# Two transformer layers on eight cores: the tiles of all four layer norms transposed by DMA

## The diff under test

The transposes of the four norms leave TensorE and their copies ScalarE. SyncE issues for each tile one DMA from SBUF to SBUF with transpose=True, which counts up one of two semaphores when it has landed. What waited for the transposes (the write to a normed buffer) and what waited for the copies (the projections) waits for these. The items take no PSUM bank any more. In a0 SyncE now walks the list of items, since it issues transposes and weight loads in turn, and six of the eight loads of x are issued by GpSimd behind the first weights. The last two transfers of a norm are waited for by SyncE at the end of its stage.

```diff
     ap: object
-    tp: object
-    ev: object
+    tr: object
     mv: object
     rstd: object
     st6: object
 
 
 def norm_state(nc, es, p):
-    sems = [es.enter_context(nc.semaphore(p + s)) for s in ("st", "rs", "ap", "tp", "ev")]
+    sems = [es.enter_context(nc.semaphore(p + s)) for s in ("st", "rs", "ap")]
+    sems.append([es.enter_context(nc.semaphore(f"{p}tr{i}")) for i in range(2)])
     mv = es.enter_context(nc.sbuf_tensor(p + "mv", [128, NT, 2], F32))
...
     if k >= 2:
-        v.wait_ge(N.tp, k - 1)
+        norm_turned(v, N, k - 2)
     v.tensor_scalar(lsc[:, k % 2, :], xs[:, ti, :], N.mv[:, ti, 0:1], N.rstd[:, ti:ti + 1],
                     ALU.subtract, ALU.mult).then_inc(N.ap, 1)
 
 
-def norm_pe_transpose(t, N, lsc, ident, tp, k):
-    t.wait_ge(N.ap, k + 1)
-    for j in range(ND):
-        mm = t.transpose(tp[:, j, :], lsc[:, k % 2, 128 * j:128 * (j + 1)], ident[:, :])
-    mm.then_inc(N.tp, 1)
-
-
-def norm_act_evac(s, N, lnT, tp, k, ti):
-    s.wait_ge(N.tp, k + 1)
-    s.activation(lnT[:, :, 128 * ti:128 * (ti + 1)], tp, AF.Copy).then_inc(N.ev, 1)
-
-
-def as_tiles(bank):
-
-    return bank.bitcast(BF16).rearrange("p (j c) -> p j c", j=ND)
-
+def norm_turn(sp, N, lsc, lnT, k, ti):
+    sp.wait_ge(N.ap, k + 1)
+    sp.dma_start(lnT[:, :, 128 * ti:128 * (ti + 1)], lsc[:, k % 2, :], transpose=True).then_inc(N.tr[k % 2], 16)
+
+
+def norm_turned(e, N, k):
+    e.wait_ge(N.tr[k % 2], 16 * (k // 2 + 1))
 
...
                         g.dma_start(cr[:, :], cr_d).then_inc(cstm, 16)
+                for x in range(2, 8):
+                    if x in (2, 4):
+                        g.wait_ge(l_v[x // 2 - 1], 16)
+                    g.dma_start(xs[:, 2 * x:2 * x + 2, :],
+                                x_in[256 * x:256 * (x + 1), :].rearrange("(n pp) m -> pp n m", pp=128)
+                                ).then_inc(l_x[x], 16)
                 g.wait_ge(l_x[7], 16)
...
                 sp.dma_start(qb[:, :], qb_d).then_inc(cstd, 16)
-                for g in range(8):
-                    if g in (2, 4):
-                        sp.wait_ge(l_v[g // 2 - 1], 16)
+                for g in range(2):
                     sp.dma_start(xs[:, 2 * g:2 * g + 2, :],
                                  x_in[256 * g:256 * (g + 1), :].rearrange("(n pp) m -> pp n m", pp=128)
                                  ).then_inc(l_x[g], 16)
-                for i in range(64):
+
+                def load(i):
                     if i >= 2:
                         sp.wait_ge(s_ws, i - 1)
                     sp.dma_start(wst[i % 2][:, :],
                                  w_d[i // 32][:, 1024 * (i % 32):1024 * (i % 32 + 1)]).then_inc(l_w[i % 2], 16)
 
+                for it in order:
+                    if it[0] == "L":
+                        norm_turn(sp, N1, lsc, lnT, it[1], it[1])
+                        if it[1] in (6, 7):
+                            load(it[1] - 6)
+                    elif it[0] == "A" and it[1] + 2 < 64:
+                        load(it[1] + 2)
+                    elif it[0] == "Q":
+                        norm_turn(sp, N2, lsn, lnT, it[1], it[1])
+                for k in (NT - 2, NT - 1):
+                    norm_turned(sp, N2, k)
+
             @blk.tensor
             def _(t):
                 t.wait_ge(cst, 1)
                 for it in order:
-                    if it[0] == "L":
-                        n = bank[it]
-                        bank_free(t, n)
-                        norm_pe_transpose(t, N1, lsc, ident, as_tiles(pj[:, n % 2, :]), it[1])
-                    elif it[0] == "P":
+                    if it[0] == "P":
                         _, s, i = it
                         c, o, n = s // 2, s % 2, bank[it]
                         bank_free(t, n)
                         if i == 0:
-                            t.wait_ge(N1.ev, 4 * c + 4)
+                            norm_turned(t, N1, 4 * c + 2)
+                            norm_turned(t, N1, 4 * c + 3)
                             t.wait_ge(l_qk[o], 16)
...
                         norm_act_rstd(s, N1, it[1], it[1], 1)
-                    elif it[0] == "L":
-                        n = bank[it]
-                        norm_act_evac(s, N1, lnT, as_tiles(pj[:, n % 2, :]), it[1], it[1])
                     elif it[0] == "S":
...
             ring.append(("D", dno[it]))
-        elif it[0] == "Q":
-            ring.append(it)
     slot = {x: n for n, x in enumerate(ring)}
...
                     sp.wait_ge(s_st[i], 16 * (F0_BG // 2))
+                for it in order:
+                    if it[0] == "Q":
+                        norm_turn(sp, N, lsc, lnT, it[1], it[1])
+                for k in (NT - 2, NT - 1):
+                    norm_turned(sp, N, k)
 
...
                             mm.then_inc((s_g, s_u)[x], 1)
-                    elif it[0] == "Q":
-                        k = slot[it]
-                        release(t, k - 4)
-                        norm_pe_transpose(t, N, lsc, ident, as_tiles(R[:, k % 4, 0:512]), it[1])
                     elif it[0] == "D":
...
     for it in order:
-        if it[0] in "PWQ" or it[0] == "A" and it[2] == 0:
+        if it[0] in "PW" or it[0] == "A" and it[2] == 0:
             banked[it] = len(banked)
     for pr in range(8):
         banked[("A", pr, 1)] = banked[("A", pr, 2)] = banked[("A", pr, 0)]
     signalled = {it: n for n, it in enumerate(it for it in order if it[0] in ("P", "W"))}
     users = sorted({n: it for it, n in banked.items() if it[0] != "A" or it[2] == 2}.items())
     users = [it for _, it in users]
-    by = ["n" if it[0] == "Q" else "q" if it[:2] == ("P", "q") else "p" for it in users]
+    by = ["q" if it[:2] == ("P", "q") else "p" for it in users]
     freed = [(x, by[:n + 1].count(x)) for n, x in enumerate(by)]
...
                         if k >= 2:
-                            g.wait_ge(N.tp, k - 1)
+                            norm_turned(g, N, k - 2)
                         g.tensor_scalar(q1c[:, k % 2, :], lx[k % 3].bitcast(I32)[:, :], am[:, ti:ti + 1],
...
                              ).then_inc(l_t1[0], 16)
+                for it in order:
+                    if it[0] == "Q":
+                        norm_turn(sp, N, q1c, q1T, it[1], it[1])
+                for k in (NT - 2, NT - 1):
+                    norm_turned(sp, N, k)
 
...
```

More of the change, by code:

```diff
@@ L189, in emit_l0attn @@
     rows, units, order = a0_order()
-    users = [it for it in order if it[0] in "LPWQKZ"]
+    users = [it for it in order if it[0] in "PWKZ"]
     bank = {it: n for n, it in enumerate(users)}
@@ L252, in bank_free @@
                 it = users[n - 2]
-                t.wait_ge({"L": N1.ev, "P": s_pe, "W": s_we, "Q": N2.ev, "K": s_ke, "Z": s_ze}[it[0]],
+                t.wait_ge({"P": s_pe, "W": s_we, "K": s_ke, "Z": s_ze}[it[0]],
                           turn[it] + 1)
@@ L463, in _ @@
                         mm.then_inc(s_wp, 1)
-                    elif it[0] == "Q":
-                        n = bank[it]
-                        bank_free(t, n)
-                        norm_pe_transpose(t, N2, lsn, ident, as_tiles(pj[:, n % 2, :]), it[1])
             @blk.scalar
@@ L515, in _ @@
                         norm_act_rstd(s, N2, it[1], it[1], 1)
-                    elif it[0] == "Q":
-                        n = bank[it]
-                        norm_act_evac(s, N2, lnT, as_tiles(pj[:, n % 2, :]), it[1], it[1])
             @blk.vector
@@ L735, in release @@
             kind, n = ring[k]
-            e.wait_ge({"G": s_si, "U": s_mu, "D": s_de, "Q": N.ev}[kind], n + 1)
+            e.wait_ge({"G": s_si, "U": s_mu, "D": s_de}[kind], n + 1)
         with nc.Block() as blk:
@@ L836, in _ @@
                         norm_act_rstd(s, N, it[1], it[1], 1)
-                    elif it[0] == "Q":
-                        k = slot[it]
-                        norm_act_evac(s, N, lnT, as_tiles(R[:, k % 4, 0:512]), it[1], it[1])
             @blk.vector
@@ L1024, in pj_out @@
             x, cnt = freed[n]
-            e.wait_ge({"p": s_pe, "q": s_qe, "n": N.ev}[x], cnt)
+            e.wait_ge({"p": s_pe, "q": s_qe}[x], cnt)
         def y_done(e, pr, m):
@@ L1225, in _ @@
                         mm.then_inc(s_pj, 1)
[L1226 to L1230, removed]
             @blk.scalar
@@ L1299, in _ @@
                                      bias=nb[:, ti:ti + 1]).then_inc(s_xh, 1)
-                    elif it[0] == "Q":
-                        k = ti = it[1]
-                        norm_act_evac(s, N, q1T, as_tiles(pj[:, banked[it] % 2, :]), k, ti)
             @blk.vector
```

## The program it belongs to

```
x = x + linear_attention(layernorm(x))     # 16 heads, Taylor features of q and k, causal
x = x + W_down(silu(W_gate n) * (W_up n))  # n = layernorm(x), int32 weights, hidden 3072
x = x + block_attention(layernorm(x))      # 16 heads, windows of 3 blocks of 64, 2 global blocks
x = x + bitlinear(silu(conv3(bitlinear(layernorm(x)))))   # 4096 hidden, ternary weights
# layernorm(x) = (x - mean) / sqrt(var + 1e-5), over the 1024 columns
# bitlinear quantizes its input by row (absmax to 127) and its weight to -1, 0, 1
```

## Where the time went without the edit

| what | value |
|---|---|
| time, 3 executions | 2054.84 us median (2052.51, 2054.84, 2273.65) |
| profiled execution | span 2059.4 us, slowest of 8 cores (2041.5 to 2059.4) |
| busy | PE 1801.3 us (87%), DVE 1194.5 (58%), ACT 963.2 (47%), POOL 107.4 (5%) |
| a0, f0, a1, g1: first matmuls at | 14.2, 469.0, 982.2, 1578.2 us |
| first projection (L335) starts | 22.3 us |
| last tile of f0 | normed 978.65 to 979.46, transposed 979.60 to 980.61, copied 980.71 to 981.73; next stage's first matmul 982.19 |
| last tile of a0 | normed 465.78 to 466.59, copied by 468.52; next stage 468.98 |
| f0, one tile of the second half | 5.6 us |

### Profiler output for the unedited kernel

How to read it: one execution, slowest core, us unless ns; L and a number is a source line. 1 busy time by engine, 2 the same in 40 slices (tenths; PEclk the granted TensorE clock), 3 DMA queues, 4 the chain that set the end, 5 groups by cost and what they waited for, 6 DMA issues and landing times. The chain is left out here.

```text
span 2059.4 us, 33323 instructions; the slowest of 8 cores (2041.5 to 2059.4 us)
## 1 busy us (share of the span) xinstructions
PE 1801.3 (87%) x11490; PEld 837.0 (41%) x11490; DVE 1194.5 (58%) x2101; ACT 963.2 (47%) x1917; POOL 107.4 (5%) x179
## 2 busy tenths in 40 slices
PE   5787798879999999999887777667797999969999
PEld 2333333334444444444344444334343444434444
DVE  3566777783553243156366656666596788865342
ACT  2444555551110011122176667777584788853231
POOL 1000000000000000000000000000362000000000
PEclk9697889999999999999999889988798999989999
DMA  9303336318884094300010001000103322233331
GB/s 218 71 22 93 113 114 155 114 61 195 224 232 137 0 214 134 62 1 1 3 31 11 12 12 32 12 2 12 32 1 114 103 72 72 81 114 123 123 105 59
DMA packets 65346, 169.08 MB, mean 82 GB/s; under 512 B 4640, under 2 KB 37536, under 8 KB 58400
## 3 DMA queue, kind: packets, MB, share of 16 engines
q1 hardware_dynamic: 58496, 134.31, 20.7%
q0 software_dynamic: 6688, 32.64, 9.4%
HBM read 166.01 MB, written 33.55 MB: 97 GB/s over the span
## 5 line engine op out<-in xcount | busy, mean ns | idle before, releaser
L796 PE MATMUL f0R<-lnT,wgu 128*128 128x512 bf16 x1536 | 334.4, 381 | 1.6 <-PEq L256 1.6
L1524 PE MATMUL g1hp<-q1T,t 128*128 128x512 bf16 x1024 | 226.1, 382 | 7.0 <-DVE g1a L1647 5.5
L1560 PE MATMUL g1hp<-g1t,q1T 128*128 128x512 fp8e4 x1024 | 223.3, 381 | 4.1 <-ACT q1T L1604 4.1
L796 PEld LDWEIGHTS f0R<-lnT,wgu 128*128 128x128 bf16 x1536 | 150.8, 98 | 184.4 <-issue 5.1
L831 ACT ACTIVATE f0si<-f0R 128x1024 bf16<-128x1024 f32 x48 | 49.2, 1026 | 358.2 <-PE f0R L796 358.2
L1279 ACT ACTIVATE a1pt<-a1T 128x768 bf16<-128x768 bf16 (+2 forms) x152 | 118.2, 785 | 84.7 <-PE a1T L1159 77.6
L857 DVE TENSOR_TENSOR f0hT<-f0si,f0R 128x1024 bf16<-128x1024 bf16 x48 | 58.6, 1220 | 167.2 <-PE f0R L796 166.9
L1524 PEld LDWEIGHTS g1hp<-q1T,t 128*128 128x128 fp8e4 x1024 | 98.6, 98 | 134.3 <-issue 21.9
L1560 PEld LDWEIGHTS g1hp<-g1t,q1T 128*128 128x128 bf16 x1024 | 100.5, 98 | 126.3 <-issue 7.1
L1090 PE MATMUL a1pj<-lnT,wqk 128*128 128x512 bf16 x512 | 145.2, 437 | 1.6 <-PEq L738 1.6
L495 ACT ACTIVATE a0bq<-a0S,a0qb 128x1024 bf16<-128x1024 f32 (+3 forms) x128 | 97.1, 791 | 59.3 <-PE a0S L399 59.0
(11 more groups left out here) (225 smaller groups left out, 2996.5 us busy)
## 6 DMA issues: line engine op xcount, KB each, us to landing
a0wst<-g1w_d SPq DMA_DIRECT2D x64, 512.0 KB, 3.9
f0wst<-g1w_d SPq DMA_DIRECT2D x32, 1024.0 KB, 6.7
hs_scr<-g1hsp SPq DMA_DIRECT2D x32, 512.0 KB, 3.2
q1T<-hs_scr SPq DMA_DIRECT2D x7, 2048.0 KB, 9.0
wgu<-f0wgu_d POOLq DMA_DIRECT2D x24, 512.0 KB, 6.9
xs<-x SPq DMA_DIRECT2D x8, 1024.0 KB, 12.3
t_scr<-f0wt SPq DMA_DIRECT2D x32, 256.0 KB, 3.8
xo<-xs SPq DMA_DIRECT2D x16, 512.0 KB, 8.9
```

The lines of the kernel that those rows point to most:

```text
L796: mm = t.matmul(R[:, k % 4, 512 * n2:512 * (n2 + 1)], wgu[:, cc % 3, x, j, :], lnT[:, j, t0 + 512 * n2:t0 + 512 * (n2 + 1)], start=(j == 0 ...
L1524: mm = t.matmul(hc[:, c % 2, 512 * n4:512 * (n4 + 1)], t1[:, c, j, :], q1T[:, j, 512 * n4:512 * (n4 + 1)], start=(j == 0), stop=(j == ND - 1))
L1560: mm = t.matmul(hp[:, dslot[ti % 4], 512 * n2:512 * (n2 + 1)], hsq[:, e % 2, c, 128 * tc:128 * (tc + 1)], t2[:, c, 512 * n2:512 * (n2 + 1) ...
```

## Expected

It took TensorE and its hand-overs with the two vector engines to bound the kernel where the change acts. Minus 9, 8 and 18, plus 7.5 and 6, gave about minus 21 us, hence 2035 us, range 2015 to 2095.

## Timing with the edit

Run time went up by 1.9%.

The changed kernel takes 2092.17 us (median; the lowest 2091.96) against 2054.97 us: ratio 1.0188, 95% interval 1.0171 to 1.0205. It is slower, by 37 us. (Ratios here, and the medians given in the experiments, leave out executions in which a die was disturbed, as the 2221.78 us one.)

The account below looks back on a forecast made before the run.

Parts of the forecast that it names:

- the 6 us at the start: Start of the kernel: third and fourth tile wait for buffers released by the first two transfers, DMA engines full; plus 6 us.
- The 9 us in the feed-forward stage: Second half of the first feed-forward block: transposes of 14 of 16 tiles leave the stream of matmuls; minus about 9 us.
- The 8 us at the end of the second attention: End of the second attention: transposes leave TensorE, with VectorE limiting the gain to some 8 us.
- The 18 us in the first attention: First attention: 28 tiles' transposes, 20 us busy and some bank waits, leave a stage with slack; minus 18 us.
- The 2.5 us at each stage end: Three stage ends: DMA latency of 4 to 5 us replaces about 2.3 us; plus 2.5 us each, 7.5 in all.
- The rival: Three stages: transfers of 8 us a tile set the pace; plus 100 us, 2150 us; slower by over 2% given 0.25.

## Afterwards

### Why the prediction was wrong

The prediction said 2035 us, faster by 1%: 35 us of TensorE's and ScalarE's work taken off the path, against 7.5 us of latency at three stage ends and 6 us at the start. Measured: 2092 against 2055 us, ratio 1.0188, slower. That 2092 still lies inside the stated range of 2015 to 2095 us is no merit of the sum: it had the wrong direction, and the case it named on the slow side, slow transfers in three stages, did not come.

**The step that failed most: the 6 us at the start.** That VectorE would wait there for its two buffers, while the DMA engines were full, was foreseen; the size was not. It rested on 4 to 5 us for a transposing DMA of 256 KB, queueing included, a value taken from ordinary transfers elsewhere in the kernel. The start grew by 34.7 us, from 21.6 to 56.3 us. A transposing DMA moves its tile in 256-byte packets, and where GpSimd's loads were under way one of these moved for each one of 3.9 KB (1298 against 1300 packets in 15 us). The first tile's took 26 us, the second's 36.3 us, and with two buffers the third and fourth tile waited behind them. This is the main cause of the slower kernel: with these four tiles back on TensorE, all else as changed, the ratio was 1.0027 (0.9988 to 1.0065) and the first projection came at 20.9 us. With the loads of weights and x held until the four had landed, each transfer took 3.0 to 3.2 us, the first projection came at 29.4 us and the kernel took 2067.8 us; with only x held, at 40.0 us and 2075.2 us. The rest of the kernel did not make up for a late start: in these three kernels the start came 35.4, 26.9 and 16.3 us earlier than in the changed kernel, and the end 32.2, 24.3 and 16.9 us. That the loads are what slows the four is shown by this; that it is by turns between two queues is read from the packet counts and was not tested apart.

**The 9 us in the feed-forward stage: right in kind, 6 to 7 us in size.** The pace of a tile in its second half went from 5.6 to 5.2 us, and the stage from 513.1 to 507.3 us, where 9 less 2.5 for its end was forecast; its end cost 1 us:

```profile
945.42 0.81 DVE L74 TENSOR_SCALAR f0lsc<-xs,f0nmv,f0nrstd 128x1024 bf16<-128x1024 f32 x1 [0.83 <-ACT f0nrstd L67]
950.61 0.81 DVE L74 TENSOR_SCALAR f0lsc<-xs,f0nmv,f0nrstd 128x1024 bf16<-128x1024 f32 x1 [0.83 <-ACT f0nrstd L67]
955.78 0.81 DVE L74 TENSOR_SCALAR f0lsc<-xs,f0nmv,f0nrstd 128x1024 bf16<-128x1024 f32 x1 [0.83 <-ACT f0nrstd L67]
```

There TensorE was busy 75.7 of 81 us before, so work taken out of TensorE was time.

**The 8 us at the end of the second attention: not there.** The pace of a tile stayed as it was: 6.5 us for most of the 16 and 5.6 us for some of the last, before and after. Where it is 6.5 us, VectorE is busy 29.4 of 32 us in both kernels, though TensorE is relieved (core 0, before and after; us, then busy us of PE, PEld, DVE, ACT and POOL, granted clock, DMA share, GB/s):

```profile
1486.00:1518.00 32.00, 29.43 (x232) 13.82 (x227) 29.41 (x65) 26.87 (x73) 20.00 (x26) 1.00 0.01 2
```

```profile
1520.00:1552.00 32.00, 27.17 (x197) 12.19 (x200) 29.39 (x65) 21.72 (x68) 20.10 (x25) 1.00 0.26 42
```

The last tiles, in the timeline of the changed kernel:

```profile
1591.15 1.12 POOL L1054 TENSOR_SCALAR a1q1c<-a1lx,a1am 128x1024 bf16<-128x1024 int32 x1 [4.44 <-DVE a1lx L1400]
1596.70 1.12 POOL L1054 TENSOR_SCALAR a1q1c<-a1lx,a1am 128x1024 bf16<-128x1024 int32 x1 [4.44 <-DVE a1lx L1400]
1602.26 1.12 POOL L1054 TENSOR_SCALAR a1q1c<-a1lx,a1am 128x1024 bf16<-128x1024 int32 x1 [4.44 <-DVE a1lx L1400]
```

GpSimd waits for VectorE each time. VectorE's instructions for such a tile take 5.2 us of the 5.56 (1.28 for the residual, 1.28 and 0.21 for the statistics, 1.22 for the maximum, 0.75 to quantize, and 0.15, 0.15, 0.16). The prediction saw VectorE close behind and still counted 8 us. Against that, the stage as a whole took 602.4 us in place of 592.4, with 141.7 us of TensorE at 1.2 GHz in place of 121.4; 6.7 of the 10 us stand ahead of the first tile of this norm (503.6 in place of 496.9 us). With the last norm alone on the DMA the stage took 589.7 us, so its own change does not cost this by itself; what lowers the clock there is not settled.

**The 18 us in the first attention: at most 3 us.** Past its first projection it took 442.0 us in place of 444.7, and 442.5 us in kernels in which it was not changed. Up to the first tile that VectorE norms for the next stage it did gain: 268.6 us in place of 277.0 (275.1 at the least in kernels in which it was not changed). From this tile on, where the second norm's transposes had been, it took 173.0 in place of 167.3 us, with 44.7 us at 1.2 GHz in place of 19.7; of these 5.7 us more, 1.2 are the longer wait at its end. With the norms of this stage alone changed (and its first four tiles on TensorE) it was the same: 268.8 and 172.4 us, 43.4 at 1.2 GHz. The transposes taken out were part of what TensorE did there. There is a second candidate: the first transfer of this norm fell beside three weight loads of 512 KB from GpSimd and took 16.7 us, and VectorE waited 6.8 us in all (core 0) for the buffers of this norm. So a gain of 6 to 8 us, not 18, was for the greater part lost again, with a lower clock and with waits for buffers beside it; the share of each was not separated.

**The 2.5 us at each stage end: mis-sized, 1 us.** From the last normed tile to the next stage it is 3.5 us in place of 2.3 in the first attention, 3.5 in place of 2.5 in the feed-forward stage and 3.4 in place of 2.5 in the second attention. The three of them cost 3 us where 7.5 was said.

**The rival, transfers of 8 us that set the pace of a tile for 14 tiles in three stages: did not happen.** Past the start a transfer lands in 3.1 to 5.2 us at the median of each norm. The 5.6 us a tile that it started from was the pace of the feed-forward stage only; in the second attention most tiles came 6.5 us apart, and in the first most came 7 to 13 us apart, so even transfers of 8 us would have added nearer 55 us than 100 (an estimate from these paces: 14 times 2.4 and 14 times 1.5 us). The rival's thought, that the double buffer turns a slow transfer into a wait of the whole kernel, was the right mechanism, in one place: the first four tiles.

### What to carry to other kernels

Before a small transfer is put on a path where something waits, look at what else its DMA engines carry at that moment, and at packet sizes, not only at bytes: here 256-byte packets beside packets of 3.9 KB got a tenth of the engines' time, and 3.1 us became 26 and 36 us. At the start of a kernel, where the loads fill the engines, keep the first tiles' transposes on TensorE if it is idle there; here it did nothing else before 22 us. And take work off an engine only where the trace shows that engine setting the pace; here that paid over a whole stage in one of three.

### What the runs showed of the hardware

- A transposing DMA of 128 x 1024 bf16, SBUF to SBUF, takes 3.1 us to land with the engines otherwise idle, and 1.23 us of the issuing queue. The Trainium skill, "Advanced Engine Details and Errata", section "X-Bar Transpose (TRN2)", says such DMAs are as fast as regular ones; the trace agrees for one alone (3.1 us against 3.8 us for an ordinary one of the same size). Beside the loads one took 36.3 us; no ordinary one of this size was issued there to compare it with.
- When they pile up, the issue itself blocks: one of the first four held SyncE's queue for 19.6 us.
- With the first attention's norms alone on the DMA, its last stretch, which TensorE did not fill (98.7 of 123 us busy before, 91.2 after), had a mean granted clock of 0.85 in place of 0.95 on the core that was read, and all eight cores moved the same way. That the missing transposes are the reason, and not another part of that change, was not tested apart.
- The second attention spent 16 to 24 us more at 1.2 GHz (median of the cores) in every kernel with the norms of the first attention or of the feed-forward stage changed, even with its own code as before, though there the cores overlap with those of the kernel before; the runs do not say why.
